# Linear attention rounds of a two-layer perceiver kernel: the next pair's value path ahead of the second tile's key-value products, and the third norm's transposes in the following round

## The chip, the cores and the metric

One NeuronCore of a Trainium2 chip runs the whole program. TensorE (PE) does the matrix products and the transposes, VectorE (DVE), ScalarE (ACT) and GpSimd (POOL) the rest, and SyncE (SP) issues the DMAs. Each engine runs its own list of instructions in order, and they meet at semaphores. The metric is the device time of the core in microseconds (us); lower is better.

## What is computed

Two layers of a perceiver block on x of 32 batches x 32 tokens x 256 channels, each with cross attention to a context, a second mixer and a feed-forward part. All the work touched here is in the first layer's first two parts:

```python
x = x + _L0_xattn_ref(_layernorm(x), ctx_768, ctx_768, Wq, bq, Wk, bk, Wv, bv)   # one head, 257 keys, softmax
x = x + _L0_attn_ref(_layernorm(x), W_qkv)                                       # 16 heads, linear attention
x = x + _L0_ffn_ref(_layernorm(x), ...)                                          # top-1 of 16 experts + shared
...
    q, k, v = jnp.split(x @ W_qkv.T, 3, axis=-1)      # then split in 16 heads of 16
    q = jax.nn.softplus(_l2_normalize(q)); k = jax.nn.softplus(_l2_normalize(k))
    kv = jnp.einsum('bhnd,bhnc->bhdc', k, v) * scale
    ksum = jnp.sum(k, axis=2) + EPS
    norm = 1.0 / jnp.einsum('bhnd,bhd->bhn', q, ksum)
    out = jnp.einsum('bhnd,bhdc,bhn->bhnc', q, kv, norm)
```

## The kernel before

The 1024 tokens are 8 tiles of 128 rows (4 batches each), worked on in 4 pairs. A short prologue does the cross attention of pair 0. Then come four rounds p = 0 to 3. Round p does the linear attention of pair p and, woven in, the whole cross attention of pair p+1 ("nxt"), so that the two chains cover each other. Rounds 0 to 2 are one loop (L1680 on PE, L777 on ACT, L1098 on DVE); round 3 has no next pair and does the first shared feed-forward products instead. After round 3 come the router, the shared and routed experts, and the second layer; nothing there is touched.

There are three layer norms per pair, each a chain over three engines: DVE takes statistics and the variance (`norm_stats`, L433), POOL takes the power -1/2 (L462), DVE normalizes both tiles (`norm_apply`, L449), PE transposes four 128x128 blocks (`transpose_norm`, L1531), ACT copies the bank out (`xnT_evac`, L697). The norm "lnA" of the next pair feeds the queries of the cross attention, "lnB" (after the cross attention is added to x) the qkv products of the linear attention, and "lnC" (after the linear attention is added) the feed-forward part: its transposed rows `xnT` are copied by POOL (L610) into `xnT_all`, which is read from the shared products on.

The order on each engine is written out by hand. On PE, `linear_tensor` (L1609) does in round p:

- the four 512-column products of q and k (`qk_0`, `qk_1`, banks 5 and 6), then trA, the transposes of the next pair's lnA, then v (bank 7);
- the next pair's queries and scores (L1536 to L1560), then the transposes `qt` of the softplus rows (bank 4);
- `kv_0_0`, `kv_0_1` (512 columns each), `ks`, the transposes of the next pair's probabilities, `kv_1_0`, `kv_1_1`;
- `context_sums` of the next pair (32-row products of 193 columns), `at` (sixteen 32-row products of 128 columns, eight per tile), then `transpose_sums` and `project_values` of the next pair (`wv_0`, `wv_1`);
- trB (lnB of the next pair, bank 6) and trC (lnC of this pair, bank 4). The next round's first product waits for ACT's copy of trB.

On DVE, `linear_vector` (L1007) begins a round with lnA of the next pair, goes on with sums of squares and an inverse root (ten small steps), then the masked copies `kv_evac` of the four key-value products (L1054), the denominators (L1043 to L1049) and probabilities (L974) between the first two and the last two, `last_key` (L983), `at_norm` (L1065), `x_lin` (L1070), `add_attn` (L989), lnB statistics, lnC statistics, lnB apply, lnC apply, and a copy `xm` (L1082). POOL (L602) does per round the powers of lnA, lnB, lnC and then the copy L610, each in this order.

Of the kernel before, what the change touches and what calls it, by code (L numbers as in the profile page):

```python
# [27 lines left out]
        qk_0 qk_1 v qt kv_0_0 kv_0_1 ks kv_1_0 kv_1_1 at trC""",  # L28
    "linear_scalar": """
        square0 square1 vblk0_0 vblk0_1 vblk0_2 vblk0_3 sp_exp0 sp_exp1 softplus0 softplus1 vblk1_0 vblk1_1 vblk1_2  # L30
        vblk1_3 qt_evac xnT_C""",
# [109 lines left out]
BT = P // S  # L141
# [81 lines left out]
def perceiver_kernel(nc, I, out):  # L223
# [4 lines left out]
    with ctx:  # L228
# [159 lines left out]
        PEB, ACB, VEB, GPB = (steps("norm_" + e) for e in ("tensor", "scalar", "vector", "gpsimd"))  # L388
        PEL, ACL, VEL, GPL = (steps("linear_" + e) for e in ("tensor", "scalar", "vector", "gpsimd"))
# [207 lines left out]
        def _(pool):  # L597
# [4 lines left out]
            def linear_gpsimd(p, nxt):  # L602
# [6 lines left out]
                pool.wait_ge(*ACL.after("xnT_C", p))  # L609
# [76 lines left out]
        def _(act):  # L686

            act.sem_inc(ACX.sem, ACX.round())
            act.sem_inc(ACL.sem, ACL.round())
            act.sem_inc(ACB.sem, ACB.round())  # L690
# [40 lines left out]
            def linear_scalar(p, nxt):  # L731
# [31 lines left out]
                if nxt is not None:  # L763
                    xnT_evac(PEB, ACB, xnT_x, bank[6], "xnT_B", "trB", nxt)
# [3 lines left out]
                act.wait_ge(*GPL.after("xnT_all", p - 1))  # L768
                xnT_evac(PEL, ACL, xnT, bank[4], "xnT_C", "trC", p)
# [6 lines left out]
            xnT_evac(PEB, ACB, xnT_x, bank[6], "xnT_B", "trB", 0)  # L776
            with act.Fori(0, NPAIR - 1) as p:  # L777
                linear_scalar(p, p + 1)
            linear_scalar(NPAIR - 1, None)
# [162 lines left out]
        def _(dve):  # L942
# [64 lines left out]
            def linear_vector(p, nxt):  # L1007
# [32 lines left out]
                for j in range(2):  # L1040
                    if j == 1:
                        dve.wait_ge(*PEL.after("ks", p))
                        nc.vector.scalar_tensor_tensor(dtmp, view(bank[7], "p (a b) -> p a b", b=D), 1e-6, fqk2[:, :, 0:D], ALU.add,  # L1043
                                                       ALU.mult).then_inc(VEL.done("den_mul"), 1)
                        dve.wait_ge(*VEL.after("den_mul", p))
                        nc.vector.reduce_sum(den, view(dtmp, "p a b -> p (a b)").rearrange("p (a b) -> p a b", b=16), AX)\
                            .then_inc(VEL.done("den"), 1)
                        dve.wait_ge(*VEL.after("den", p))
                        nc.vector.reciprocal(den, den).then_inc(VEL.done("rden"), 1)  # L1049
                        if nxt is not None:  # L1050
                            probabilities_T(nxt)
# [5 lines left out]
                    if nxt is not None and j == 1:  # L1057
                        last_key(nxt)
                if nxt is None:
                    shared_hidden(0)  # L1060
                    shared_hidden(1)
# [14 lines left out]
                if nxt is not None:  # L1076
                    apply_linear(nxt)
                wait_alone(dve, *PEL.after("trC", p - 1))
# [437 lines left out]
        def _(pe):  # L1516
# [5 lines left out]
            pe.sem_inc(PEL.sem, PEL.round())  # L1522
            pe.sem_inc(PEB.sem, PEB.round())
# [85 lines left out]
            def linear_tensor(p, nxt):  # L1609
# [21 lines left out]
                pe.wait_ge(*VEL.after("unit1", p))  # L1631
                for j in range(2):
# [4 lines left out]
                for j in range(2):  # L1637
                    for hf in range(2):
                        if j == 1:
                            pe.wait_ge(*(ACL.after("qt_evac", p) if hf == 0 else VEL.after("kv_evac0_0", p)))  # L1640
                        mm(bank[KV[j][hf]], fqk[j][:, D + hf * P:D + (hf + 1) * P],
                           view(vblk[j][:, hf, :, :], "p a b -> p (a b)")).then_inc(PEL.done(f"kv_{j}_{hf}"), 1)
                    if j == 0:

                        pe.wait_ge(*ACL.after(f"vblk1_{BT - 1}", p))
                        for i in range(2):
                            last = mm(bank[7][:, i * D:(i + 1) * D], K["same"], fqk[i][:, D:2 * D])
                        last.then_inc(PEL.done("ks"), 1)
                        if nxt is not None:
                            transpose_probabilities(nxt)  # L1650
                if nxt is not None:
                    context_sums(nxt)
                for j in range(2):
# [6 lines left out]
                if nxt is not None:  # L1660
                    transpose_sums(nxt)
                if nxt is not None:
                    project_values(nxt)
                if nxt is not None:
                    transpose_norm(VEB, PEB, bank[6], xnx, "trB", "lnB", nxt)
# [3 lines left out]

                transpose_norm(VEL, PEL, bank[4], xn, "trC", "lnC", p)  # L1670
# [8 lines left out]
            transpose_norm(VEB, PEB, bank[6], xnx, "trB", "lnB", 0)  # L1679
            with pe.Fori(0, NPAIR - 1) as p:  # L1680
# [354 lines left out]
```

## Time and profile before

| | |
|---|---|
| median of 3 runs | 694.34 us (693.76 to 700.42) |
| the profiled execution | 695.76 us, its span 694.0 us |
| PE busy | 614.6 us, 89% of the span |
| DVE / ACT / POOL busy | 54% / 33% / 9% |
| rounds start on PE (first q/k product) | 37.53, 68.90, 100.05, 130.91 us |
| TensorE clock granted, mean over the span | 0.945 |

A round is the time from one first q/k product to the next. "PEclk" 1.00 is 2.4 GHz and 0.50 is 1.2 GHz. Busy intervals of consecutive PE rows can overlap, since products are pipelined.

### The profile page before, as it was taken

The numbers are of one execution on the slowest core, as the hardware profiler recorded it, in microseconds if no ns is written. First come the engines' busy times: TensorE is split into PE (matmuls) and PEld (weight loads), VectorE is DVE, ScalarE is ACT, GpSimd is POOL, SyncE is SP. The second block draws the span as 40 slices with busy tenths as digits, with TensorE's granted clock in tenths as the row PEclk, the third lists the DMA queues.
The fourth block names the chain that finished last, engine by engine and source line by source line (L and its number), as shares of the span: only waits on it lengthen the run. The fifth ranks groups of instructions, "written<-read, shape, count | busy, mean of one in ns | idle before, by whom it ended". The sixth has DMA issues, their size and how long they took to land.

```text
span 694.0 us, 11055 instructions
## 1 busy us (share of the span) xinstructions
PE 614.6 (89%) x3488; PEld 476.0 (69%) x3488; DVE 375.9 (54%) x1031; ACT 229.5 (33%) x553; POOL 64.3 (9%) x79
## 2 busy tenths in 40 slices
PE   4687878789899999979999999999977898999977
PEld 3344545455498998858868868868765787786866
DVE  2247576563321121247828738648567786878822
ACT  1142515244111111024444343333333452725412
POOL 0000010100400100230000002000001111020100
PEclk9689999998999999989999999999987899999989
DMA  9954269970329887135250430520000000000000
GB/s 240 283 136 140 54 190 379 294 233 1 121 93 331 301 296 257 37 125 168 65 165 1 135 94 0 161 68 2 1 0 0 1 1 16 0 0 15 0 16 16
DMA packets 53998, 76.96 MB, mean 111 GB/s; under 512 B 5413, under 2 KB 42630, under 8 KB 53966
## 3 DMA queue, kind: packets, MB, share of 16 engines
q1 hardware_dynamic: 52430, 72.37, 33.5%
q0 software_dynamic: 1536, 4.20, 1.7%
q8 instruction: 17, 0.28, 0.2%
q14 instruction: 15, 0.12, 0.1%
HBM read 68.39 MB, written 8.16 MB: 110 GB/s over the span
## 4 chain that ended last, share of the span: by engine, by line
PE 61%; issue 21%; DVE 8%; DMA 3%; POOL 3%; ACT 2%; POOLq 0%; SPq 0%; DVEq 0%; ACTq 0%
PE ps L1518 55%; PE ps L1841 2%; DMA big<-expert_in 2%; PE ps L1858 2%; PE ps L1531 1%; POOL big L462 1%; DVE big L1460 1%; POOL expert_in L623 1%; DVE big L1477 1%; DVE big L449 1%; DVE big L1377 1%; POOL big L638 1%; ACT big L697 1%; PE ps L1967 1%; DMA big<-in_consts 1%
## 5 line engine op out<-in xcount | busy, mean ns | idle before, releaser
L1518 PE MATMUL ps<-big 128*128 128x256 f32 (+17 forms) x2992 | 568.7, 371 | 30.7 <-ACT big L881 4.4
L1518 PEld LDWEIGHTS ps<-big 128*128 128x128 f32 (+7 forms) x2992 | 417.9, 184 | 144.5 <-issue 58.4
L842 ACT ACTIVATE big<-ps,big 128x257 f32<-128x257 f32 x64 | 30.4, 476 | 82.1 <-DVE big L1317 44.2
L1195 DVE TENSOR_TENSOR big<-big,ps 128x512 f32<-128x512 f32 x16 | 11.0, 688 | 68.4 <-ACT big L798 68.4
L1531 PE MATMUL ps<-big 128*128 128x128 f32 x80 | 16.2, 332 | 30.3 <-DVE big L449 22.8
L462 POOL TENSOR_TENSOR big<-big 128x2 f32<-128x2 f32 x20 | 14.3, 714 | 288.8 <-DVE big L442 284.0
L697 ACT COPY big<-ps 128x512 f32<-128x512 f32 x20 | 11.7, 586 | 75.4 <-PE ps L1531 75.4
L1531 PEld LDWEIGHTS ps<-big 128*128 128x128 f32 x80 | 10.6, 162 | 36.2 <-DVE big L449 26.2
L1312 DVE TENSOR_REDUCE big<-ps 128x1 f32<-128x257 f32 x64 | 27.0, 422 | 14.4 <-PE ps L1518 14.1
L1287 DVE TENSOR_SCALAR big<-ps 64x512 f32<-64x512 f32 x16 | 10.2, 678 | 36.3 <-PE ps L1518 36.3
L1408 DVE SCALAR_TENSOR_TENSOR big<-big 128x256 f32<-128x256 f32 x72 | 29.2, 477 | 0.8 <-ACT big L891 0.8
L1326 DVE SCALAR_TENSOR_TENSOR big<-big,ps 128x192 f32<-128x192 f32 x64 | 26.5, 414 | 5.3 <-PE ps L1518 4.4
L794 ACT COPY big<-ps 128x256 f32<-128x256 f32 x16 | 6.0, 373 | 66.7 <-PE ps L1718 66.7
L1334 DVE COPY big<-ps 128x256 f32<-128x256 f32 x64 | 26.8, 418 | 0.9 <-PE ps L1858 0.9
L1841 PE MATMUL ps<-big 128*128 128x128 f32 x128 | 25.1, 277 | 1.6 <-DVE big L1319 1.5
L1858 PE MATMUL ps<-big 128*128 128x128 f32 x128 | 24.6, 274 | 0.3 <-DVE big L1326 0.3
L846 ACT COPY big<-ps 128x256 f32<-128x256 f32 x64 | 23.3, 364 | 4.3 <-PE ps L1841 4.0
L1319 DVE TENSOR_SCALAR big<-big 128x257 f32<-128x257 f32 x64 | 22.8, 357 | 2.3
L1841 PEld LDWEIGHTS ps<-big 128*128 128x128 f32 x128 | 16.8, 141 | 10.2 <-DVE big L1319 3.2
L669 POOL TENSOR_TENSOR big<-big 128x512 f32<-128x512 f32 x8 | 11.5, 1454 | 106.0 <-ACT big L922 106.0
L449 DVE TENSOR_SCALAR big<-big 128x256 f32 (+1 forms) x40 | 16.3, 449 | 7.7 <-POOL big L462 7.3
L1858 PEld LDWEIGHTS ps<-big 128*128 128x128 f32 x128 | 17.6, 140 | 2.2 <-DVE big L1326 0.8
(175 smaller groups left out, 504.2 us busy)
## 6 DMA issues: line engine op xcount, KB each, us to landing
big<-in_e_gu SPq DMA_DIRECT2D x16, 1024.0 KB, 7.8
big<-in_ctx_N SPq DMA_DIRECT2D x16, 768.0 KB
big<-in_ctx_T SPq DMA_DIRECT2D x16, 514.0 KB
big<-in_e_dn SPq DMA_DIRECT2D x16, 512.0 KB, 8.9
big<-in_ctx_T SPq DMA_DIRECT2D x16, 257.0 KB
big<-in_ctx_last SPq DMA_DIRECT2D x8, 384.0 KB
expert_in<-big SPq DMA_DIRECT2D x1, 2944.0 KB, 19.3
big<-expert_in SPq DMA_DIRECT2D x16, 128.0 KB, 6.5
```

The source lines that it names most:

```text
L449: nc.vector.tensor_scalar(dst(j), src(j), mv[:, j, 0:1], rstd[:, j:j + 1], ALU.subtract, ALU.mult).then_inc(V.done(f"{tag}_norm{j}"), 1)
L842: nc.scalar.activation(pr3[s % 4], bank[s % 2][:, 0:KEYS], ACT.Exp, bias=nmx3[:, s % 4:s % 4 + 1], accum_out=sm3[:, s % 4:s % 4 + 1]).then ...
L846: nc.scalar.copy(view(pT3[s % 2], "p a b -> p (a b)"), bank[2 + s % 2][:, 0:2 * P])\
L1312: nc.vector.reduce_max(nmx3[:, s % 4:s % 4 + 1], bank[s % 2][:, 0:KEYS], AX, negate=True)\
L1319: nc.vector.tensor_scalar_mul(pr3[u % 4], pr3[u % 4], rs3[:, u % 4:u % 4 + 1]).then_inc(VE3.done(f"norm{u}"), 1)
L1326: nc.vector.scalar_tensor_tensor(op3[u % 2][:, 0:DC], cLb[b // BT][:, b % BT, :], pr3[u % 4][:, KEYS - 1:KEYS], bank[4 + u % 2][:, 0:DC], ...
L1334: nc.vector.tensor_copy(oT3[:, b // BT, :, 4 * g:4 * g + 4, b % BT * S:(b % BT + 1) * S], view(bank[6 + u % 2][:, 0:2 * P], "p (c h s) -> ...
L1408: nc.vector.scalar_tensor_tensor(view(cv[:, c, :], "p (b s) -> p b s", s=S), xp[:, c, :, k:k + S], m_conv[:, c, k:k + 1], view(cv[:, c, :] ...
L1518: return nc.tensor.matmul(o, l, r, start=first, stop=last)
L1531: last = nc.tensor.transpose(bk[:, k * PW + j * P:k * PW + (j + 1) * P], rows[j][:, k * P:(k + 1) * P], ident)
L1841: last = nc.tensor.transpose(bank[2 + u % 2][:, c * P:(c + 1) * P], pr3[u % 4][:, c * P:(c + 1) * P], ident)
L1858: last = nc.tensor.transpose(bank[6 + u % 2][:, c * P:(c + 1) * P], op3[u % 2][:, c * P:(c + 1) * P], ident)
```

## The change

On PE, in a round with a next pair, the transposes of the next pair's probabilities come ahead of `ks`, and `context_sums`, `transpose_sums` and `project_values` come ahead of `kv_1_0` and `kv_1_1`. The transposes trC leave the end of round p and stand behind the q/k products of round p+1 (behind round 3 for the last pair), with step names of their own; trB goes to bank 7 instead of 6, and `qk_1` (bank 6) now waits for the earlier pair's `at_norm`, which reads bank 6. DVE follows: the probabilities ahead of the denominators; `last_key`, `add_attn` and the lnB statistics ahead of the last two masked copies; lnB apply directly behind these, ahead of `at_norm`. ACT's copy of trC stands behind the two squares of the following round. Round 0 is taken out of the loops of PE and ACT, because it has no earlier pair. The number of products, vector steps and DMAs is the same.

```diff
             def linear_scalar(p, prev, nxt):
...
                     nc.scalar.activation(fqk[j], bank[5 + j], ACT.Square)\
                         .then_inc(ACL.done(f"square{j}"), 1)
+                if prev is not None:
+                    linear_norm(prev)
...
-                act.wait_ge(*GPL.after("xnT_all", p - 1))
-                xnT_evac(PEL, ACL, xnT, bank[4], "xnT_C", "trC", p)
...
+                masked_sums(0)
+                if nxt is not None:
+                    probabilities_T(nxt)
+                dve.wait_ge(*PEL.after("ks", p))
...
+                if nxt is not None:
+                    last_key(nxt)
+                    add_attn(nxt)
+                    stats_linear(nxt)
+                masked_sums(1)
+                if nxt is not None:
+                    apply_linear(nxt)
...
-                if nxt is not None:
-                    add_attn(nxt)
-                    stats_linear(nxt)
                 wait_alone(dve, *VEL.after("x_lin", p))
                 norm_stats(dve, VEL, "lnC", p, xt, 1e-5)
-                if nxt is not None:
-                    apply_linear(nxt)
...
                 for j in range(2):
+                    if j and prev is not None:
+                        wait_alone(pe, *VEL.after("at_norm", prev))
...
+                if prev is not None:
+                    pe.wait_ge(*VEL.after("kv_evac1_1", prev))
+                    transpose_norm(VEL, PTL, bank[4], xn, "trC", "lnC", prev)
                 if nxt is not None:
                     transpose_norm(VEX, PEX, bank[0], xnx, "trA", "lnA", nxt)
...
+                key_values(0)
+                if nxt is not None:
+                    transpose_probabilities(nxt)
...
                 if nxt is not None:
                     context_sums(nxt)
+                    transpose_sums(nxt)
+                    project_values(nxt)
+                key_values(1)
...
-                    transpose_norm(VEB, PEB, bank[6], xnx, "trB", "lnB", nxt)
+                    transpose_norm(VEB, PEB, bank[7], xnx, "trB", "lnB", nxt)
...
-                transpose_norm(VEL, PEL, bank[4], xn, "trC", "lnC", p)
```

The second half of a round on PE, before. 128x512 are key-value products, L1566 transposes of probabilities, 32x193 the context sums, 32x128 `at`, L1581 the transposes of the sums, 128x256 behind them `project_values`, L1531 trB and trC.

```order
L1518 MATMUL ps<-big 128x512 [waits linear_scalar_done]
...
L1518 MATMUL ps<-big 128x512 [waits linear_vector_done]
...
L1518 MATMUL ps<-big 32x193 [waits attn0_vector_done]
...
L1518 MATMUL ps<-big 32x128 [waits linear_vector_done]
...
L1581 MATMUL ps<-big 128x128 [waits attn0_vector_done]
...
L1518 MATMUL ps<-big 128x256 [waits attn0_scalar_done]
...
L1531 MATMUL ps<-big 128x128 [waits norm_vector_done]
...
L1531 MATMUL ps<-big 128x128 [waits linear_vector_done]
```

The same stretch of PE's list in the change (rounds 1 and 2); L1518 has become L1531, L1581 is L1595, L1531 is L1545.

```order
L1531 MATMUL ps<-big 32x193 [waits attn0_vector_done]
...
L1595 MATMUL ps<-big 128x128 [waits attn0_vector_done]
...
L1531 MATMUL ps<-big 128x256 [waits attn0_scalar_done]
...
L1531 MATMUL ps<-big 128x512 [waits linear_scalar_done]
...
L1531 MATMUL ps<-big 128x512 [waits linear_vector_done]
...
L1531 MATMUL ps<-big 32x128 [waits linear_vector_done]
...
L1545 MATMUL ps<-big 128x128 [waits norm_vector_done]
```

The two products of the second tile and `at` have moved behind the value projection, trB stands directly behind `at`, and the last transposes (those that wait for linear_vector) are gone from here.

The first part of a round on PE in the change, in rounds 1 and 2, from the q/k products on (the second pair of them now waits for the vector engine). The first group of L1545 is trC of the earlier pair, the second, which waits for attn0_vector, is trA.

```order
L1531 MATMUL ps<-big 128x512 [waits norm_scalar_done]
...
L1531 MATMUL ps<-big 128x512 [waits linear_vector_done]
...
L1545 MATMUL ps<-big 128x128 [waits linear_vector_done]
...
L1545 MATMUL ps<-big 128x128 [waits attn0_vector_done]
...
L1531 MATMUL ps<-big 128x256 x4
```

trC has come between the q/k products and trA; before, trA followed the products directly.

DVE's list in the change, from the value path to the end of the loop's round. L1001 is `add_attn`, L442/L445/L447 norm statistics, L1055 the masked copies, L454 norm apply, L1083 `at_norm`, L1088 `x_lin`, L1095 `xm`.

```order
L1001 SCALAR_TENSOR_TENSOR big<-ps,big 128x256 [waits attn0_tensor_done]
...
L447 TENSOR_SCALAR big<-big 128x2 [waits norm_vector_done]
...
L1055 TENSOR_TENSOR big<-ps,big 128x512 [waits linear_tensor_done]
...
L454 TENSOR_SCALAR big<-big 128x256 [waits attn0_tensor_done,norm_gpsimd_done]
L454 TENSOR_SCALAR big<-big 128x256
...
L1083 TENSOR_TENSOR big<-ps,big 128x512 [waits linear_tensor_done]
...
L1088 TENSOR_TENSOR big<-big 128x512
...
L447 TENSOR_SCALAR big<-big 128x2 [waits linear_vector_done]
L454 TENSOR_SCALAR big<-big 128x256 [waits linear_transposes_tensor_done,linear_gpsimd_done]
...
L1095 TENSOR_SCALAR big<-big 128x256
```

Before, the order was masked copies, `at_norm`, `x_lin`, `add_attn`, lnB statistics, lnC statistics, lnB apply, lnC apply: lnB apply stood behind lnC statistics and now stands ahead of `at_norm`.

## Rows read from the trace of the kernel before

**Rows 1.** Timeline of PE, round 1: start, length, instruction, [idle before, what ended it].

```profile
73.89 0.60 PE L1531 MATMUL ps<-big 128*128 128x128 f32 x4
78.88 2.00 PE L1518 MATMUL ps<-big 128*128 128x256 f32 x8 [0.93 <-ACT big L703]
81.69 1.95 PE L1518 MATMUL ps<-big 128*32 128x257 f32 x32 [0.82 <-ACT big L709]
84.07 2.75 PE L1518 MATMUL ps<-big 128*128 128x512 f32 x8
86.65 0.60 PE L1566 MATMUL ps<-big 128*128 128x128 f32 x4
87.09 1.88 PE L1518 MATMUL ps<-big 128*128 128x512 f32 x4
89.25 2.39 PE L1518 MATMUL ps<-big 128*32 128x193 f32 x64 [0.28 <-DVE big L974]
91.57 0.33 PE L1581 MATMUL ps<-big 128*128 128x128 f32 x1
92.53 2.00 PE L1518 MATMUL ps<-big 128*128 128x256 f32 x8 [0.30 <-ACT big L722]
98.33 1.92 PE L1531 MATMUL ps<-big 128*128 128x128 f32 x8 [3.80 <-DVE big L449]
```

**Rows 2.** Timeline of DVE and ACT, second half of round 1.

```profile
85.99 0.69 DVE L1054 TENSOR_TENSOR big<-ps,big 128x512 f32<-128x512 f32 x1 [0.17 <-PE ps L1518]
86.85 0.69 DVE L1043 SCALAR_TENSOR_TENSOR big<-ps,big 128x512 f32<-128x512 f32 x1 [0.17 <-PE ps L1518]
88.56 0.63 DVE L974 COPY big<-ps 128x512 f32<-128x512 f32 x1
89.18 1.27 DVE L1054 TENSOR_TENSOR big<-ps,big 128x512 f32<-128x512 f32 x2
93.70 0.49 DVE L989 SCALAR_TENSOR_TENSOR big<-ps,big 128x256 f32 x1 [0.44 <-PE ps L1518]
96.53 0.75 DVE L437 BATCH_NORM_STATS2 big<-big 128x6 f32 x2
97.86 1.54 DVE L449 TENSOR_SCALAR big<-big 128x256 f32 x4
100.09 0.75 DVE L437 BATCH_NORM_STATS2 big<-big 128x6 f32 x2 [0.23 <-issue]
...
99.12 0.59 ACT L697 COPY big<-ps 128x512 f32<-128x512 f32 x1 [6.32 <-PE ps L1531]
```

**Rows 3.** Timeline of DVE and POOL, start of round 1.

```profile
69.11 0.75 DVE L437 BATCH_NORM_STATS2 big<-big 128x6 f32 x2 [0.29 <-issue]
69.92 0.61 POOL L610 COPY big<-big 128x512 f32 x1 [2.33 <-ACT big L697]
70.64 0.69 POOL L462 TENSOR_TENSOR big<-big 128x2 f32<-128x2 f32 x1
71.37 0.74 DVE L449 TENSOR_SCALAR big<-big 128x256 f32 x2 [0.81 <-POOL big L462]
```

**Rows 4.** Timeline of DVE at the end of round 3, third norm alone.

```profile
151.40 0.68 DVE L1065 TENSOR_TENSOR big<-ps,big 128x512 f32<-128x512 f32 x1
155.04 0.73 DVE L449 TENSOR_SCALAR big<-big 128x256 f32<-128x256 f32 x2 [0.81 <-POOL big L462]
```

**Rows 5.** Timeline of PE elsewhere: three waits of different length.

```profile
300.03 0.86 PE L1531 MATMUL ps<-big 128*128 128x128 f32 x4 [2.88 <-DVE big L449]
527.04 1.09 PE L1953 MATMUL ps<-big 128*128 128x128 f32 x8 [2.70 <-DVE big L1414]
575.06 0.66 PE L1967 MATMUL ps<-big 128*128 128x128 f32 x4 [1.45 <-DVE big L1469]
```

**Rows 6.** By window, clock behind waits: us, PE, PEld, DVE, ACT, POOL, PEclk, DMA, GB/s.

```profile
99.16:102.58 3.42, 3.42 (x7) 1.83 (x8) 2.28 (x9) 1.14 (x2) 1.30 (x2) 0.50 1.05 253
300.55:303.96 3.41, 2.73 (x8) 1.94 (x8) 0.29 (x2) 0.59 (x1) 2.02 (x3) 0.50 0.28 83
```

More of the change, by code:

```diff
@@ L689, in _ @@
             act.sem_inc(ACL.sem, ACL.round())
+            act.sem_inc(ATL.sem, ATL.round())
             act.sem_inc(ACB.sem, ACB.round())
@@ L729, in shared_silu, with linear_norm, linear_scalar @@
                 nc.scalar.activation(sgate[s % 2], bank[2 * (s % 2)], ACT.Silu).then_inc(SHA.done(f"silu{s}"), 1)
-            def linear_scalar(p, nxt):
+            def linear_norm(p):
+                act.wait_ge(*GPL.after("xnT_all", p - 1))
+                xnT_evac(PTL, ATL, xnT, bank[4], "xnT_C", "trC", p)
+            def linear_scalar(p, prev, nxt):
                 for j in range(2):
@@ L763, in linear_scalar @@
                 if nxt is not None:
[L764 removed]
+                    xnT_evac(PEB, ACB, xnT_x, bank[7], "xnT_B", "trB", nxt)
                 if nxt is None:
@@ L775, in _ @@
             context_sums(0)
[L776 to L779, printed above, removed]
+            xnT_evac(PEB, ACB, xnT_x, bank[7], "xnT_B", "trB", 0)
+            linear_scalar(0, None, 1)
+            with act.Fori(1, NPAIR - 1) as p:
+                linear_scalar(p, p - 1, p + 1)
+            linear_scalar(NPAIR - 1, NPAIR - 2, None)
+            linear_norm(NPAIR - 1)
             shared_silu(2)
@@ L1039, in linear_vector, with masked_sums @@
                     row_maxima(nxt)
[L1040 to L1049, printed above, removed]
-                        if nxt is not None:
-                            probabilities_T(nxt)
+                def masked_sums(j):
                     for hf in range(2):
@@ L1522, in _ @@
             pe.sem_inc(PEL.sem, PEL.round())
+            pe.sem_inc(PTL.sem, PTL.round())
             pe.sem_inc(PEB.sem, PEB.round())
@@ L1636, in linear_tensor, with key_values @@
                 last.then_inc(PEL.done("qt"), 1)
-                for j in range(2):
+                def key_values(j):
                     for hf in range(2):
                         if j == 1:
-                            pe.wait_ge(*(ACL.after("qt_evac", p) if hf == 0 else VEL.after("kv_evac0_0", p)))
+                            pe.wait_ge(*(ACL.after("qt_evac", p) if hf == 0 else VEL.after("kv_evac0_1", p)))
                         mm(bank[KV[j][hf]], fqk[j][:, D + hf * P:D + (hf + 1) * P],
                            view(vblk[j][:, hf, :, :], "p a b -> p (a b)")).then_inc(PEL.done(f"kv_{j}_{hf}"), 1)
[L1643 to L1650, printed above, removed]
+                key_values(0)
+                if nxt is not None:
+                    transpose_probabilities(nxt)
+                pe.wait_ge(*ACL.after(f"vblk1_{BT - 1}", p))
+                for i in range(2):
+                    last = mm(bank[7][:, i * D:(i + 1) * D], K["same"], fqk[i][:, D:2 * D])
+                last.then_inc(PEL.done("ks"), 1)
                 if nxt is not None:
                     context_sums(nxt)
+                    transpose_sums(nxt)
+                    project_values(nxt)
+                key_values(1)
                 for j in range(2):
@@ L1678, in _ @@
             project_values(0)
-            transpose_norm(VEB, PEB, bank[6], xnx, "trB", "lnB", 0)
-            with pe.Fori(0, NPAIR - 1) as p:
-                linear_tensor(p, p + 1)
-            linear_tensor(NPAIR - 1, None)
+            transpose_norm(VEB, PEB, bank[7], xnx, "trB", "lnB", 0)
+            linear_tensor(0, None, 1)
+            with pe.Fori(1, NPAIR - 1) as p:
+                linear_tensor(p, p - 1, p + 1)
+            linear_tensor(NPAIR - 1, NPAIR - 2, None)
+            pe.wait_ge(*VEL.after("kv_evac1_1", NPAIR - 1))
+            transpose_norm(VEL, PTL, bank[4], xn, "trC", "lnC", NPAIR - 1)
             def shared_down(t):
```

33 lines of the change are left out of this document (20 added, 13 removed).

## The prediction

> **What bounds the kernel now.** I read the page first: PE is busy 89% of the span, no other engine above 54%, so time is PE's work plus the places where PE stands. The waits of PE in the four rounds come next, and the timeline of PE in round 1 shows where they are: 3.80 us at 98.33, ended by DVE's norm apply, against 0.93, 0.82, 0.30 and 0.28 for all others [rows 1]. Rounds 0 and 2 have the same wait. The timeline of DVE says why: the value projection starts at 92.53 [rows 1], x_attn0 at 93.70, and then both norms' statistics stand in the queue before lnB apply at 97.86 [rows 2]; PE's transposes follow 0.47 later. Last, the windows on the clock: it is 0.50 from 99.16 to 102.58 [rows 5, 6], that is, 1.2 instead of 2.4 GHz just behind that wait. The q/k products from 100.05 on lose half of the 2.53 us to 102.58, some 1.3 us. So a round of 31.15 us (68.90 to 100.05) pays the wait and then the clock.
>
> **The tail of a round (removed: the long wait).** I count from S, the start of the scores on PE, 81.69 in round 1 [rows 1]. In the change:
> - kv_0 starts where it did, S+2.38 (84.07). From 84.07 to 86.65 stand two products of 512 and ks, in 2.58; a 512 counts 0.86 and ks the rest, 0.86. The probabilities' transposes take 0.44 (86.65 to 87.09) [rows 1]. So transposes end at S+4.54, ks at S+5.4.
> - DVE's second masked copy starts at 85.99, S+4.30, the copy of the probabilities 0.6 later, S+4.90; it was at 88.56 [rows 2], behind the denominators. The context sums followed it by 0.69 (88.56 to 89.25 [rows 1]): they start at S+5.59, just behind ks.
> - The denominators start 0.2 behind ks, S+5.59, and hold DVE 1.71 (86.85 to 88.56 [rows 2]): last_key at S+7.30. Its results are ready for PE 0.48 later, S+7.78. From the sums' transposes to the value projection took 0.96 (91.57 to 92.53 [rows 1]): S+8.74. x_attn0 follows by 1.17 (93.70 [rows 2]): S+9.91.
> - From x_attn0 to the end of the lnB statistics, where DVE is free again, took 2.83 (93.70 to 96.53 [rows 2]): S+12.74. PE has meanwhile done kv_1 (8.74 + 1.70 + 1.71 = S+12.15), so the two masked copies run at once, in 1.27 [rows 2]. They end at K = S+14.01. POOL's power for lnB is hidden under them.
> - From K: `at` of the second tile 0.5, lnB apply beside it, the second tile's transposes at K+0.75, ACT's copy 0.42 behind (98.33+0.37 to 99.12), 0.59 long, 0.06 to PE [rows 1, 2]: the next q/k products at K+1.82.
>
> S to the next round is thus 15.83. It was 100.05 - 81.69 = 18.36 in round 1. Round 0 gains 2.4 outright, as nothing precedes its q/k products. PE's longest waits there are now 1.5 (S+12.58 to K+0.07, for the masked copies) and 0.9 twice.
>
> **The front of a round (added: a wait for trA).** At 2.4 GHz q/k take 8 x 0.43 = 3.42 from t = 0, K+1.82; trC ends at 3.85. trA now comes late, because lnA's statistics of the next pair stand on DVE behind the whole of lnC of the earlier pair, which formerly was finished in the shadow of the tail:
> - at_norm at K+0.80, lnC apply 3.64 later (151.40 to 155.04 [rows 4]), K+4.44 = t 2.62. From lnC apply to the next round's statistics were 100.09 - 98.63 = 1.46 (the third of four applies that begin at 97.86 [rows 2]): t 4.1.
> - From statistics to power took 1.53 (69.11 to 70.64 [rows 3]): t 5.6. POOL is second in this: its list has the copy L610 of the earlier pair ahead of lnA's power, and ACT feeds the copy only behind the second square and trC. The second square ends near t 4.1 (3.42, then a pass of 0.6, as ACT's copy of 512 columns in [rows 2]), the xnT copy takes 0.6, POOL's copy follows by 0.2, and its power by 0.72 (69.92 to 70.64 [rows 3]): t 5.6 too, so either holds. Queued behind POOL's copy is this power, and behind it trA, v and all queries.
> - Apply follows by 0.73 (70.64 to 71.37 [rows 3]), the transposes by 0.47: trA at t 6.8, 0.15 longer than before, as its two halves come 0.37 apart.
>
> PE waits 2.96 us (3.85 to 6.81). From trA to the scores were 7.80 (73.89 to 81.69 [rows 1]), now 7.95. S = t 14.76, against 12.79. The inverse roots on DVE start some 2 us later too, still 0.6 ahead of need. Without clock losses a round is 14.76 + 14.01 + 1.82 = 30.59: 0.56 less than round 1, 0.27 less than round 2 (130.91 - 100.05 = 30.86).
>
> **Round 3** has no trA, so no such wait; it gains the 1.3 of clock and pays trC's 0.43: 0.8 less (estimate). Its end is in the old order, since it has no next pair.
>
> Sum at full clock: 2.4 + 0.56 + 0.27 + 0.8 = 4.0 us less.
>
> **What the new wait does to the clock.** Waits of 2.88 and 3.80 us [rows 1, 5] each had the clock at 0.50 for 3.4 us from 0.5 and 0.8 us behind their end [rows 6]; a wait of 2.70 stands among the same rows, of the same kind. At 575.06 a wait of 1.45 [rows 5] left it at 1.00. The new 2.96 is on the falling side. Behind it PE has 5.1 us of v, queries and keys with one gap of 0.9, all on the path to the scores. A stretch of 3.4 us at half speed with 0 to 0.9 us of gap in it costs (3.4 - 0.4) / 2 = 1.5 us; bounds are 0.9 (half the stretch falls in gaps) and 1.7 (none). Rounds 1 and 2: 3.0 us given back.
>
> Forecast: 4.0 - 3.0 = 1.0 us less. On the profiled 695.76 that is 694.8; the median of the three runs is 694.34, 1.4 below it, and on it 693.3.
>
> Downstream nothing changes but the start. The context DMAs wait for ov_evac, which comes earlier in a round; peeling adds code on PE and ACT but round 3 was straight-line code before without a stall.
>
> **Rivals.**
> - *Two falls a round* (slower, 697.3). The waits of 1.5 and 0.86 us around `at` and trB leave PE about 0.9 us of small products in 3.3 us. If that brings the clock down too, the q/k products lose 1.3 as they do today, in rounds 1, 2 and 3, and this goes through trC, ACT and POOL's copy to trA without slack: 4.0 us back, 3.0 over the old time. It decides at the clock of the second half of the q/k products. For it: 0.9 of 3.3 is as thin as today's 98.33 surroundings; against it: no single wait there is over 1.5. The Trainium skill ("TensorE: Matmul & The Clock Gate", section "HAM oscillation — how this bites in real kernels") says that a wait recurring in every pass can send every pass off at the half clock. By that rule, taken for both waits, this rival's time would come; the trace agrees for the 3.80 us waits, three of three.
> - *The clock holds* (690.3). If the 2.96 us wait leaves it at 2.4 GHz, only the 4.0 us count. The 2.88 us row speaks against it.
> - *Low for two stretches* (696.3). Behind 300.55 the clock stayed at 0.50 for a second 3.4 us, because the products there were sparse. If gaps of 0.9 and 0.8 in the queries do that here, each of rounds 1 and 2 loses another 1.5 us. PE is fuller here than there.
> - *The gap only moves.* If last_key or the value projection were held by ACT or the denominators by 2.4 us, tail and old tail are equal and only front costs stay: 694.34 - 0.8 + 2 x 2.0 + 1.5 = some 699. ACT has nothing between qt's copy and the sums' copies, which speaks against it.
>
> **How the numbers follow.** Chances: forecast 0.45, two falls 0.26, clock holds 0.13, two stretches 0.08, gap moves 0.04, something unseen 0.04. The point is the likeliest, 693.3. The range 690.0 to 698.0 takes in the first four and the clock's bounds (0.9 to 1.7 for 1.5, twice). About 1%, 6.9 us, is what a measurement of this kernel can tell from no change. Faster by more, under 687.4, needs a gain that no row gives: 0.04. Slower by more, over 701.3, needs two rivals together: 0.05. Same: 0.91.
>
> **What would show it.** The 3.8 us wait of PE for DVE's apply should be gone in the rounds, and trB should stand 0.9 us ahead of the next q/k products. Round 0 should last 29.0 (31.37 before). In rounds 1 and 2 there should be one wait of about 3.0 us ahead of trA, ended by DVE's apply, and the power of lnA on POOL directly behind the copy L610 (by its old line). The clock should be 1.00 in the q/k products and 0.50 in v and the queries. The value projection should start at S+8.7, the masked copies of the second tile end at S+14.0. I am wrong if trA comes directly behind trC, if the q/k products run at half speed, or if round 1 is under 30 or over 33.5.

## The result, and the profile of the changed kernel

| | before | after |
|---|---|---|
| median, same chip, in turns | 693.78 us (11 runs, 692.85 to 700.42) | 689.69 us (11 runs, 686.22 to 696.09) |
| ratio after to before | | 0.9931, interval 0.9905 to 0.9956 |
| profiled execution, its span | 695.76, 694.0 us | 688.3, 686.6 us |
| PE busy | 614.6 us | 608.8 us |
| mean granted clock | 0.945 | 0.964 |
| rounds start on PE | 37.53, 68.90, 100.05, 130.91 | 36.91, 65.62, 96.33, 127.02 |
| trC behind round 3 | 155.51 | 151.07 |

The change is 0.7% faster, 4.1 us by the medians of this set; the forecast was 693.3 us. The profiled executions differ by more, 7.4 us of span, and the table splits it: 0.6 ahead of round 0; 3.8 in the rounds, which took 31.37, 31.15, 30.86, 24.60 and now take 28.71, 30.71, 30.69, 24.05; and 3.0 behind them (538.5 against 535.5 us from trC to the end), where the code is the same. Only the 3.8 can belong to the change, and 0.2 of it is the clock at the start of round 0, which is low for part of the q/k products in both kernels (5.48 and 5.26 us for eight). Ratios here and below are worked out from runs taken in turns, without slow ones (one each of e4_trc_only and e7_early_norm), so they need not be the quotient of two medians.

The page of the changed kernel, busy times and the clock in 40 slices:

```profile
PE 608.8 (89%) x3488; PEld 471.0 (69%) x3488; DVE 375.4 (55%) x1031; ACT 229.6 (33%) x553; POOL 64.3 (9%) x79
PEclk9999999989999999999999999999986999999989
```

The timeline of PE from the end of round 0 to the start of round 2 answers to [rows 1]. Columns: start, length, instruction, and the idle time before it with what ended it.

```profile
63.72 0.64 PE L1531 MATMUL ps<-big 128*32 128x128 f32 x16 [0.94 <-DVE big L1055]
64.29 0.66 PE L1545 MATMUL ps<-big 128*128 128x128 f32 x4
65.62 3.70 PE L1531 MATMUL ps<-big 128*128 128x512 f32 x8 [0.68 <-ACT big L703]
69.16 0.60 PE L1545 MATMUL ps<-big 128*128 128x128 f32 x4
72.55 0.76 PE L1545 MATMUL ps<-big 128*128 128x128 f32 x4 [2.79 <-DVE big L454]
73.14 3.62 PE L1531 MATMUL ps<-big 128*128 128x256 f32 x16
77.70 2.00 PE L1531 MATMUL ps<-big 128*128 128x256 f32 x8 [0.93 <-ACT big L709]
80.52 1.95 PE L1531 MATMUL ps<-big 128*32 128x257 f32 x32 [0.82 <-ACT big L715]
...
88.23 0.33 PE L1595 MATMUL ps<-big 128*128 128x128 f32 x1 [0.56 <-DVE big L995]
89.19 4.29 PE L1531 MATMUL ps<-big 128*128 128x256 f32 x28 [0.19 <-ACT big L728]
94.42 0.65 PE L1531 MATMUL ps<-big 128*32 128x128 f32 x16 [0.94 <-DVE big L1055]
96.33 3.70 PE L1531 MATMUL ps<-big 128*128 128x512 f32 x8 [0.68 <-ACT big L703]
```

The wait of 3.80 us at a round's end is gone. trB stands at 64.29, straight behind `at`, and the next q/k products 0.68 us behind it. In its place is one wait of 2.79 us, ahead of trA at 72.55, again for DVE's apply (L449 of before is L454 now). Round 2 has the same, 2.77.

The timeline of DVE, ACT and POOL in front of trA answers to [rows 3]:

```profile
68.22 0.74 DVE L454 TENSOR_SCALAR big<-big 128x256 f32 x2 [0.81 <-POOL big L467]
...
69.69 0.75 DVE L442 BATCH_NORM_STATS2 big<-big 128x6 f32 x2 [0.29 <-issue]
69.86 0.58 ACT L703 COPY big<-ps 128x512 f32<-128x512 f32 x1
...
70.63 0.61 POOL L615 COPY big<-big 128x512 f32 x1 [2.45 <-ACT big L703]
70.81 0.45 DVE L447 TENSOR_SCALAR big<-big 128x2 f32<-128x2 f32 x1
71.34 0.70 POOL L467 TENSOR_TENSOR big<-big 128x2 f32<-128x2 f32 x1
72.08 0.74 DVE L454 TENSOR_SCALAR big<-big 128x256 f32 x2 [0.81 <-POOL big L467]
```

Read it backwards from trA: DVE's apply at 72.08 waits for POOL's power at 71.34. That power is behind two things: DVE's variance, ending at 71.26, which comes late because lnA's statistics (69.69) stand behind the whole of lnC (apply at 68.22); and POOL's own copy L615, ending at 71.24, which waited for ACT's copy of trC at 69.86. Both paths end within 0.02 us.

The windows around this wait, to be set beside [rows 6] (us, PE, PEld, DVE, ACT, POOL busy, PEclk, DMA share, GB/s):

```profile
70.10:72.50 2.40, 0.00 (x0) 0.00 (x0) 1.49 (x7) 0.34 (x1) 1.31 (x2) 1.00 0.52 146
72.50:76.00 3.50, 3.45 (x18) 2.98 (x19) 3.21 (x11) 1.51 (x4) 0.00 (x0) 1.00 0.02 6
```

PE does nothing for the first window, and yet the clock stays at 1.00 in the second. The 3.0 us that the forecast gave back here (1.5 in each of two rounds) were not given back.

### The profile page after: what moved, and what is told of

Its sections match the earlier page's. It is cut to its first block, busy times and chain, and to the rows that moved or that the text cites. A ratio compares the mean times of both kernels' runs of the same rounds, so it can differ in the third digit from the quotient of the medians.

```text
span 686.6 us, 11015 instructions
## 1 busy us (share of the span) xinstructions
PE 608.8 (89%) x3488; PEld 471.0 (69%) x3488; DVE 375.4 (55%) x1031; ACT 229.6 (33%) x553; POOL 64.3 (9%) x79
## 4 chain that ended last, share of the span: by engine, by line
PE 71%; issue 10%; DVE 9%; ACT 4%; POOL 2%; DMA 2%; POOLq 0%; DVEq 0%; SPq 0%; ACTq 0%
PE ps L1531 64%; PE ps L1862 2%; PE ps L1879 2%; PE ps L1545 2%; DVE big L1473 1%; ACT big L703 1%; POOL expert_in L628 1%; DMA big<-in_consts 1%; DVE big L1490 1%; DVE big L454 1%; DVE big L1390 1%; POOL big L643 1%; POOL big L467 1%; PE ps L1739 1%; DVE big L1055 1%
## 5 line engine op out<-in xcount | busy, mean ns | idle before, releaser
L1531 PE MATMUL ps<-big 128*128 128x256 f32 (+16 forms) x2992 | 564.5, 370 | 32.8 <-ACT big L703 5.9
L1531 PEld LDWEIGHTS ps<-big 128*128 128x128 f32 (+6 forms) x2992 | 413.7, 183 | 144.4 <-issue 55.9
L1545 PE MATMUL ps<-big 128*128 128x128 f32 x80 | 14.3, 304 | 25.2 <-DVE big L454 16.9
L1545 PEld LDWEIGHTS ps<-big 128*128 128x128 f32 x80 | 9.9, 152 | 30.5 <-DVE big L454 19.3
L1862 PE MATMUL ps<-big 128*128 128x128 f32 x128 | 25.1, 277 | 1.6 <-DVE big L1332 1.5
L1879 PE MATMUL ps<-big 128*128 128x128 f32 x128 | 24.6, 273 | 0.3 <-DVE big L1339 0.3
L454 DVE TENSOR_SCALAR big<-big 128x256 f32 (+1 forms) x40 | 16.3, 450 | 11.7 <-POOL big L467 11.7
```

Of the source, the lines that this page charges most:

```text
L454: nc.vector.tensor_scalar(dst(j), src(j), mv[:, j, 0:1], rstd[:, j:j + 1], ALU.subtract, ALU.mult).then_inc(V.done(f"{tag}_norm{j}"), 1)
L1531: return nc.tensor.matmul(o, l, r, start=first, stop=last)
L1545: last = nc.tensor.transpose(bk[:, k * PW + j * P:k * PW + (j + 1) * P], rows[j][:, k * P:(k + 1) * P], ident)
L1862: last = nc.tensor.transpose(bank[2 + u % 2][:, c * P:(c + 1) * P], pr3[u % 4][:, c * P:(c + 1) * P], ident)
L1879: last = nc.tensor.transpose(bank[6 + u % 2][:, c * P:(c + 1) * P], op3[u % 2][:, c * P:(c + 1) * P], ident)
```

## The experiments

### e1_again: the same kernel again

No edit; five rounds, beside the kernels of the next three experiments.

> The changed kernel once more, with a profile of another execution. Schedule theory: round 0 28.7 us, rounds 1 and 2 30.7 each if the clock holds at 2.4 GHz behind the 2.8 us wait for the next pair's first norm. Clock theory (the fall behind that wait is there in some executions and not in others): single times spread from 686 to 696, and if this profile shows a fall in round 1 or 2 that round has 32.2 us. Rival (the wait never lowers the clock): rounds 30.7 in every profile and the spread comes from later stages.

Measured: 693.73 us (12 runs, 686.33 to 696.37) against 695.48 of before (29 runs), ratio 0.9961 (0.993 to 0.9992). So the gain on this chip is smaller, 1.8 us by the medians, and the intervals of the two sets overlap. In the profile rounds 1 to 3 are the same to 0.1 us, with waits of 2.78 and 2.77 ahead of trA and no low clock in them; round 0 takes 28.99 instead of 28.71, as more of its q/k products run at the low clock (5.54 us for eight). The single times stand in two bunches, 686.3 to 689.6 (four) and 693.0 to 696.4 (eight).

### e2_fill: the new wait filled with useless products

```
                     transpose_norm(VEL, PTL, bank[4], xn, "trC", "lnC", prev)
+                if prev is not None and nxt is not None:
+                    for _ in range(3):
+                        mm(bank[3], K["same"], wqkv[:, 0, 0:2 * D])
```

The three products go to a bank that is overwritten later; nobody reads them.

> Three 512-column products of no use to the result (2.56 us at 2.4 GHz) fill the 2.8 us wait ahead of trA in rounds 1 and 2; nothing waits for them. Clock theory: no fall behind the wait in any execution, so the slow executions go: single times 686 to 690, median 687.5. Rival (the spread is made elsewhere): the same 686 to 696 and a median near 689.7. If products fed to idle PE delay trA, rounds 1 and 2 are longer than 30.7.

Measured: 690.31 us (12 runs, 686.01 to 695.67), ratio 0.9922 (0.9893 to 0.9951). PE's wait shrinks to 0.21, rounds 1 and 2 stay at 30.7, and the spread stays as wide. So in the profiled execution there was no clock loss here to take away. The median is 3.4 us below that of e1_again, but the intervals overlap (0.9951 against 0.993 at their near ends), so whether the filling helps in some executions is not settled by it.

### e3_value_only: the value path alone moved ahead

```
-                if prev is not None:
-                    pe.wait_ge(*VEL.after("kv_evac1_1", prev))
-                    transpose_norm(VEL, PTL, bank[4], xn, "trC", "lnC", prev)
...
+                pe.wait_ge(*VEL.after("kv_evac1_1", p))
+                transpose_norm(VEL, PTL, bank[4], xn, "trC", "lnC", p)
```

trC goes back to the end of its own round, behind trB, and ACT's copy of it with it.

> The changed kernel with trC back at the end of its own round (behind trB), the value path still ahead of the second key-value products. Schedule theory: PE stands some 4 us for the third norm ahead of trC, the next q/k products start 4.1 us later (about 5.9 us behind the last masked copy instead of 1.8), trA follows them at once; a round is some 31.2 us plus 1.3 of clock: 694 to 697, no gain over before. Rival (the value path alone carries the gain): 690.

Measured: 698.32 us (12 runs, 695.69 to 705.32), ratio 1.0045 (1.0014 to 1.0077): slower than before, and 1 us over the range that I had expected. The timeline of PE at the end of its round 0, and the window behind it:

```profile
68.22 1.03 PE L1543 MATMUL ps<-big 128*128 128x128 f32 x4 [3.83 <-DVE big L454]
69.04 4.93 PE L1529 MATMUL ps<-big 128*128 128x512 f32 x8
```

```profile
68.31:71.73 3.42, 3.42 (x8) 1.84 (x9) 2.22 (x9) 0.59 (x1) 1.30 (x2) 0.50 0.57 160
```

The wait has the old size but now stands ahead of trC: with lnB early, PE stands for lnC instead. Moving the value path alone only renames the wait, and the clock falls behind it as before, in three of three rounds; behind round 1's end it stays down for two stretches (99.03 to 105.86 us).

### e4_trc_only: the third norm's transposes alone moved

The order of before, on PE and DVE, with trC in the next round as in the change (part of the edit, set against the kernel before; trB stays in bank 7):

```
-            linear_scalar(NPAIR - 1, None)
+            linear_scalar(NPAIR - 1, NPAIR - 2, None)
+            linear_norm(NPAIR - 1)
```

> The kernel before with trC alone moved behind the next round's q/k products. Schedule theory: the next q/k products start 0.3 us earlier and trC is paid 0.4 later; the 3.8 us wait stays: within 1 us of before, 693 to 695. Rival (trC's move carries the gain): 690.

Measured: 706.48 us (6 runs, 702.29 to 714.12), ratio 1.0168 (1.0126 to 1.0209). Rounds 0 to 2 take 30.8, 37.3, 34.3. I had expected about the old time, and missed by 12 us. The timeline of PE, and then of ACT, POOL and DVE, in round 1:

```profile
65.77 0.76 PE L1546 MATMUL ps<-big 128*128 128x128 f32 x4 [3.80 <-DVE big L454]
67.21 6.76 PE L1532 MATMUL ps<-big 128*128 128x512 f32 x8 [0.68 <-ACT big L703]
...
77.04 1.12 PE L1546 MATMUL ps<-big 128*128 128x128 f32 x4 [2.64 <-DVE big L454]
```

```profile
74.00 0.60 ACT L744 ACTIVATE big<-ps 128x512 f32<-128x512 f32 x1 [2.38 <-PE ps L1532]
74.50 0.58 ACT L703 COPY big<-ps 128x512 f32<-128x512 f32 x1
75.28 0.61 POOL L615 COPY big<-big 128x512 f32 x1 [9.20 <-ACT big L703]
75.85 0.69 POOL L467 TENSOR_TENSOR big<-big 128x2 f32<-128x2 f32 x1
76.57 0.74 DVE L454 TENSOR_SCALAR big<-big 128x256 f32 x2 [7.71 <-POOL big L467]
```

The old wait for trB stays, the fall of the clock behind it nearly doubles the q/k products (6.76 us for eight instead of 3.70, as the clock stays down for two stretches, 66.56 to 73.39), and a second wait of 2.64 comes in front of trA, though DVE has nothing to do for 7.71 us before its apply. The chain is POOL's: its list has the copy of the earlier pair's rows ahead of lnA's power, the copy waits for ACT's copy of trC, and that one stands behind the squares of q and k. When lnA is early and the copy is not, the queue's order alone makes the wait. Here it adds up with the slow clock, since the squares themselves are late.

### e5_look, e9_look, e10_look, e11_look: the changed kernel, single executions

No edit. They were run to see how often the clock falls behind the new wait, and where the spread of the times arises.

> The changed kernel, one more profiled execution, since its times lie in two bunches (686 to 690 and 693 to 696) and the two profiles so far are of the lower. Theory (the clock falls behind the 2.8 us wait in the slower executions): a profile of 693 or more has rounds 1 and 2 of about 32.2 us with the clock at 0.5 in v and the queries; one under 690 has both at 30.7. Rival (the bunches are made in the later stages): rounds 1 and 2 of 30.7 in either case.

> The changed kernel, a further profiled execution: all three so far (688.3, 689.6 and 691.8) kept the clock at 2.4 GHz behind both 2.8 us waits, and differ by falls in the later stages. Theory A (the clock falls behind this wait in part of the executions): a slow one, 693 or more, has rounds 1 and 2 of 32.2 or more, as the one with the longer wait had (33.0). Theory B (the wait never brings it down): 30.7 in this one too, and the difference lies behind the four rounds.

> As the look before: theory A 32.2 or more in rounds 1 and 2 where the time is 693 or more, theory B 30.7 always.

> As the two looks before: theory A 32.2 or more in rounds 1 and 2 where the time is 693 or more, theory B 30.7 always.

Measured: 691.84, 690.78, 694.45 and 696.07 us. With the first profile and e1_again these are six executions with two such waits each, all of 2.77 to 2.79 us. One of the twelve is followed by a fall, in round 1 of e9_look. The timeline of PE and the windows there:

```profile
73.65 1.11 PE L1545 MATMUL ps<-big 128*128 128x128 f32 x4 [2.79 <-DVE big L454]
```

```profile
73.33:76.75 3.42, 3.10 (x10) 2.61 (x11) 3.18 (x11) 0.59 (x1) 0.00 (x0) 0.50 0.05 14
76.80:80.00 3.20, 2.47 (x12) 1.82 (x10) 2.44 (x8) 2.26 (x6) 0.00 (x0) 1.00 0.00 0
```

Round 1 took 32.10 us there (66.72 to 98.82) against 30.7 elsewhere: a fall costs 1.4 us, near the 1.5 of the forecast. Its frequency was wrong, not its price.

Length alone does not decide. The same norm chain runs once more at about 295 us, in code that the change does not touch, and there PE's wait is shorter. In the first profile of the changed kernel:

```profile
294.72 0.77 PE L1545 MATMUL ps<-big 128*128 128x128 f32 x4 [2.63 <-DVE big L454]
```

```profile
296.09:299.50 3.41, 3.34 (x8) 2.68 (x9) 0.00 (x0) 0.02 (x1) 1.47 (x2) 0.50 0.38 108
```

This is the wait of 2.88 us in [rows 5]. It took 2.41 to 2.88 us over the fourteen profiles of all kernels here, and the clock came down in every one, from 0.47 us ahead of its end to 1.47 behind. PE had been busy for 10.67 us ahead of it, against 4.1 in the rounds ahead of the 2.79. One difference is that the transposes behind it are followed by a further wait of 0.68 us, and those of trA are not; no run tests whether that matters.

The longer of these executions do not differ in the rounds: those of e10_look and e11_look, with no fall, take 114.31 and 114.05 us from round 0 to the trC behind round 3. They differ ahead of and behind them. Round 0 starts between 34.14 (e1_again) and 38.07 us (e11_look, with the clock at 0.50 from 20.60 to 41.08). The windows of the part from 505 us to the end, in the first profile of the changed kernel and then in e10_look:

```profile
505.00:686.60 181.60, 160.00 (x757) 130.46 (x757) 124.31 (x308) 74.32 (x146) 20.49 (x19) 0.92 0.02 6
```

```profile
505.00:692.70 187.70, 167.56 (x756) 135.97 (x754) 124.39 (x307) 74.43 (x146) 20.92 (x19) 0.88 0.02 6
```

The instructions are the same (to missing records), as are DVE's and ACT's busy times. PE is busy 7.6 us longer at a mean clock of 0.88 instead of 0.92, and the stretch takes 6.1 us more. This is code that the change does not touch. From 145 us to the end, the stretches at 0.50 add up to 47.8 us in the first profile and to 64.9 us in that of e10_look.

### e6_long_wait: the new wait made 0.7 us longer

```
                 if nxt is not None:
+                    nc.vector.memset(view(kvm[0], "p a b c -> p (a b c)"), 0.0)
                     stats_attn(nxt)
```

The buffer is overwritten later in the round, so it is only time on DVE ahead of lnA's statistics.

> The changed kernel with a memset of 1024 columns (about 1.07 us, of no use) on DVE ahead of the next pair's first-norm statistics: the wait ahead of trA grows from 2.8 to about 3.8 us in rounds 1 and 2. Clock theory: every such wait now brings the clock down, so each of the two rounds costs 1.0 by the wait and 1.5 by the clock over a round with the clock up: rounds of 33.2, and no single time under 690. Rival (the clock does not depend on this wait): rounds of 31.7 and 2 us on the median.

Measured: 694.86 us (10 runs, 691.15 to 696.03), ratio 0.9986 (0.996 to 1.0011). The timeline of PE in round 1 and the window behind it:

```profile
71.86 0.76 PE L1546 MATMUL ps<-big 128*128 128x128 f32 x4 [3.45 <-DVE big L454]
```

```profile
72.88:76.29 3.41, 3.41 (x9) 2.69 (x8) 3.00 (x13) 0.96 (x3) 0.00 (x0) 0.50 0.01 2
```

The memset took 0.91 us, where I had counted 1.07, and the wait grew by 0.66 instead of 1.0. With the waits at 3.45 and 3.37 the clock falls behind both; in round 2 it stays down for two such stretches. The rounds take 33.04 and 33.9. Of the 2.3 us over 30.7 in round 1, 0.67 is the longer wait and 1.7 the clock. By the profiles, 0.7 us more of DVE's time in two rounds thus cost 2.3 + 3.2 = 5.5 us; by the medians 5.2 us against the first set of the changed kernel, but only 1.1 us against e1_again's.

### e7_early_norm: lnA a round earlier

DVE takes lnA's statistics of the pair after next behind `apply_linear` and applies it behind `x_lin`; POOL's list becomes lnB, lnA, lnC; on PE trA stands straight behind q/k and trC behind v.

```
-                if nxt is not None:
-                    stats_attn(nxt)
-                    apply_attn(nxt)
...
                 if nxt is not None:
                     apply_linear(nxt)
+                    if nxt2 is not None:
+                        stats_attn(nxt2)
...
                 nc.vector.tensor_tensor(xpair, xpair, dtmp, ALU.add).then_inc(VEL.done("x_lin"), 1)
+                if nxt2 is not None:
+                    apply_attn(nxt2)
```

> The changed kernel with the cause of the new wait taken away: DVE does the statistics of the pair after next's first norm behind lnB apply and applies it behind x_lin, ahead of lnC; on POOL its power stands ahead of lnC's power and the copy; on PE trA follows the q/k products at once and trC stands behind v. Schedule theory: the 2.8 us wait goes, but lnC on DVE now precedes the inverse roots, which come some 2 us later, and ACT's queries' copy stands behind the exponentials: rounds 1 and 2 about 29.0 instead of 30.7, total 3 us under the changed kernel: 686 to 688. Rival (the roots bind fully): rounds 30.5, no gain.

Measured: 691.06 us (6 runs, 683.52 to 693.9), ratio 0.9896 (0.9847 to 0.9945). PE's wait ahead of trA is gone and rounds 1 and 2 take 28.73 and 28.27, 2.0 and 2.4 less than the changed kernel's. Part of the wait comes back ahead of the scores, 1.82 and 1.55 us instead of 0.82. The median is 3 us over the 686 to 688 that I had expected. The profiled execution, 692.3 us, was a long one: from trC to its end it took 542.7 us, against 535.5 in the first profile of the changed kernel. Its clock also fell at the start of round 3 (0.50 from 122.63 to 126.04), behind waits of only 0.92 and 0.68 us around the end of `at` and trB. That is the place of the rival with two falls a round; the changed kernel did not fall there in any of its six profiles.

### e8_before_fill: the kernel before, its old wait filled

```
                 if nxt is not None:
                     project_values(nxt)
+                    for _ in range(4):
+                        mm(bank[3], K["same"], wqkv[:, 0, 0:2 * D])
```

The four products have no reader. Nothing else is changed: DVE's order, and so the time at which lnB is ready, is that of before.

> The kernel before with four 512-column products of no use (3.4 us at 2.4 GHz) in its 3.8 us wait ahead of trB, rounds 0 to 2; nothing waits for them. Clock theory: the clock no longer falls behind the wait, q/k products and trB/trC run at 2.4 GHz, each of rounds 1 to 3 is 1.3 us shorter: 4 us less, near 691. Rival (the clock falls anyway or the products delay trB): no change or slower.

Measured: 688.31 us (6 runs, 684.28 to 689.72), ratio 0.9887 (0.9851 to 0.9922), 7.2 us less than before. The timeline of PE around the place of the old wait:

```profile
87.82 5.44 PE L1518 MATMUL ps<-big 128*128 128x256 f32 x16 [0.30 <-ACT big L722]
93.62 1.57 PE L1531 MATMUL ps<-big 128*128 128x128 f32 x8 [0.37 <-DVE big L449]
95.23 3.69 PE L1518 MATMUL ps<-big 128*128 128x512 f32 x8
```

The transposes come no sooner behind the value projection than in [rows 1] (5.80 us, 87.82 to 93.62, as 92.53 to 98.33). But the q/k products behind them run at full clock, 3.69 us for eight, and rounds 1 to 3 take 29.58, 29.41 and 23.52 instead of 31.15, 30.86 and 24.60. That is the price of the fall alone: 1.6, 1.5 and 1.1 us. No low clock stands anywhere between 38 and 147 us.

From the first q/k product to the trC behind round 3 that makes 113.95 us against 117.98 of before, 4.0 less, as I had expected. The changed kernel takes 114.16. So of the 7.2 us between the medians the rounds explain 4.0; the profile is shorter by 3.3 us ahead of round 0 and by 2.6 behind the rounds too, in code that is the same, and the intervals of e8_before_fill and of the change (first set) overlap. At full clock the two can be compared round by round:

| round | 0 | 1 | 2 | 3 |
|---|---|---|---|---|
| e8_before_fill | 31.44 | 29.58 | 29.41 | 23.52 |
| changed kernel | 28.71 | 30.71 | 30.69 | 24.05 |

The new order saves 2.7 us once (0.3 of it by the clock in the q/k products), in round 0, where no lnC of an earlier pair holds up lnA. In rounds 1 and 2, with the clock up in both, it is 1.1 and 1.3 us longer than the old one, and 0.5 in round 3. What rounds 1 to 3 gained over before is the clock, and not the shorter wait.

### e12_early_fill: both

e7_early_norm with one useless product of 512 columns between the two tiles of `at` and one of 256 behind trB.

> The kernel with the next pair's first norm ahead of lnC, and in addition products of no use in the waits of the round's end: one of 512 columns between the two halves of at, one of 256 behind trB, in rounds 0 to 2. Without them the clock fell at the end of round 2 in the profile. Clock theory: no fall from round 1 to the end of round 2, rounds 1 and 2 of 28.3 to 28.7, total 683 to 688 with a median near 686, under all versions so far. Rival (the products hold back at, trB or the q/k products by more than they keep): rounds over 29 and a median of 690.

Measured: 687.19 us (6 runs, 685.96 to 691.9), ratio 0.9906 (0.9873 to 0.9939) against 694.6. The window from the end of round 0's q/k products into round 3:

```profile
42.60:145.00 102.40, 91.47 (x618) 54.51 (x617) 69.80 (x187) 44.22 (x107) 7.40 (x11) 1.00 0.68 215
```

The clock is full throughout, and rounds 1 and 2 take 28.72 and 28.34. The median lies inside the 683 to 688 that I had expected. It has the lowest median of all, but its ratio's interval overlaps those of e7 and e8, and of the change in its first set. e8 is the one whose interval lies below e1_again's (0.9922 against 0.993).

## Why the prediction was off, step by step

- **What bounds the kernel** held in part: the one long wait of a round was where PE lost time, by its length and by the clock. But e8_before_fill leaves the length and takes 4.0 us out of the rounds, as much as the change, so in rounds 1 to 3 the clock was what the change gained. That the length could be gained too, e7_early_norm shows (28.73 and 28.27).
- **The tail** held. From the scores' start S to the next q/k products was forecast as 15.83 us and is 15.81 (80.52 to 96.33). The value projection was to start at S+8.74 and starts at S+8.67 (89.19). Two small misses cancel: the masked copies end at S+13.85 instead of S+14.01, and the next q/k products come 1.96 behind them instead of 1.82.
- **The front** held. S was put at t 14.76 and is at 14.90 (65.62 to 80.52); the wait ahead of trA was put at 2.96 and is 2.79: trC starts at t 3.54 instead of 3.42 and takes 0.60 instead of 0.43, and trA starts at t 6.93 instead of 6.81. lnA's statistics start at t 4.07 (forecast 4.1), its power at t 5.72 (5.6). That DVE's order and POOL's queue are of equal weight here also held, and e4 shows POOL's alone.
- **Rounds 0 to 3** gained 2.66, 0.44, 0.17, 0.55, forecast 2.4, 0.56, 0.27, 0.8: 3.8 us instead of 4.0.
- **The clock behind the new wait** is the step that failed. The forecast took 2.96 us as certain to bring the clock down, in rounds 1 and 2, because a 2.88 and a 3.80 had [rows 5, 6], and gave back 3.0 us. Of twelve waits of 2.77 to 2.79 us one was followed by a fall, of 1.4 us. So the expected cost is 2 x 1.4 / 12 = 0.2 us for an execution, not 3.0. With that the sum is 694.34 - 4.0 + 0.2 = 690.5, and 689.69 was measured in the first set (693.73 in the second is near the forecast's 693.3, but by luck: its profile has no fall there either). The mistake was to carry a row over from another place as a rule. Where the 2.88 stood, 2.41 to 2.88 us brought the clock down in fourteen profiles of fourteen; between the rounds' products 2.77 to 2.79 did in one case of twelve. The 2.70 of [rows 5] was no support either: the clock fell only at 529.24, inside a second wait of 2.02 us that ends at 530.16. A wait of this length between the rounds' products had no row of its own, and both outcomes deserved a like chance.
- **Two falls a round** did not come. The q/k products run at full clock, 3.70 us for eight, with waits of 0.94 (put at 1.5) and 0.68 around `at` and trB. It was a sound rival: e7_early_norm fell there once in three round ends, behind 0.92 and 0.68.
- **Low for two stretches** did not come in the changed kernel: e9_look's one fall lasted a single stretch. In e6_long_wait it came behind one of the two waits, that of 3.37 us (103.60 to 110.42), and the round was 3.2 us longer, 0.6 of it by the wait, although PE had v and the queries to do as in the change.
- **The clock holds** (690.3) is what happened.
- **The gap only moves** did not happen in the way it was priced, but it is what e3 does: without trC's move the wait passes from trB to trC at full length. And in rounds 1 and 2 of the change the gap did move, from trB to trA, at 2.8 of its 3.8 us; the rounds got shorter only because the clock did not follow it down.
- **The range** ended at 690.0, 0.3 us above the median that came. It held nothing for the spread of the untouched part. From trC behind round 3 to the end, the six profiles of the changed kernel have 535.5, 539.3, 538.8, 535.5, 542.5 and 542.3 us. The medians of the changed kernel's two sets differ by 4.0 us (689.69 and 693.73) with rounds alike in their profiles, and the lower end should have stood a few us under the best case.

What stays open: why the clock holds behind 2.79 us here and fell behind 2.41 to 2.88 us at about 295 us and (in e4) behind 2.64. The runs show how often, not by what. And whether the gain of the change is nearer 4.1 or 1.8 us is not settled beyond the two intervals.

## What to carry to other kernels

A wait of TensorE has two prices, its length and the half clock behind it, and the second can be taken away without removing the first: before reordering a kernel, put useless products into the wait and see what is left (here four products in each of three rounds took 4.0 us out of the rounds, as much as the whole reordering's 3.8). Compare rounds in the profiles, and not medians alone, where the rest of the kernel moves by several us from one execution to the next. When one norm chain is moved ahead, write down which chain is next in each in-order queue, POOL's too, since each half of this change alone made the kernel slower (+0.45% and +1.7%). Where the traces have no wait of that length in such a place, give both outcomes of the clock their chance, and put the spread of the untouched rest into the range.

## What the runs showed of the hardware

- **Falls by length of wait.** Waits of 3.37 to 3.83 us inside the rounds were followed by 0.50 every time (three in before, three each in e3 and e4, two in e6), those of 2.77 to 2.79 once in twelve, and those of 2.64 and 2.63 ahead of trA in e4 once in two. At about 295 us, 2.41 to 2.88 us went with a fall in all fourteen profiles, and in e7 a fall came behind waits of 0.92 and 0.68. So no single length divides the cases. The Trainium skill ("TensorE: Matmul & The Clock Gate", section "HAM oscillation — how this bites in real kernels") describes a wait that recurs in every pass as leaving every pass to start at the half clock. That is what e3, e4 and e6 do, and what the changed kernel does not.
- **A fall's price** in a dense stretch was 1.1 to 1.7 us (e8 against before 1.6, 1.5 and 1.1, e9 1.4, e6 1.7) for one stretch of 3.42 us at 0.50.
- **The same code, 7 us apart.** The part behind the rounds took 535.5 to 542.7 us over the six profiles of the changed kernel and those of e3 and e7, at equal instructions; the clock's falls go with the difference (from 145 us on 47.8 us at 0.50 in the shortest, 64.9 in the longest).
- **DVE beside POOL.** The variance of lnA at 70.81 took 0.45 us and ended 0.02 behind POOL's copy that runs from 70.63 to 71.24; the same instruction without such a neighbour takes 0.17 (at 67.24 of the same execution, and at 70.41 in e6_long_wait, where it starts behind the end of the copy). This agrees with the Trainium skill ("SBUF — State Buffer", section "SBUF: two separate sides"), where the port pair that the two engines share is held by one of them for a whole instruction; the runs show the two ends, not the port. It lies on the path to trA, but its 0.28 us cost next to nothing here, since POOL's power stands behind that same copy in its own queue.
